# Attention behind the softmax: V's two parts in one stationary block, the division behind the product

## The edit

V's high and low parts go into one tile, v_two: for each pair of heads seven blocks of 32 columns, the first two heads' high parts in blocks 0 and 4, their low parts in blocks 2 and 6, zeros elsewhere. The 128-column window from block 0 gives high part, zeros, low part, zeros for the first head; the one from block 3 gives zeros, high part, zeros, low part for the second; so one matmul puts a head's high-part product into PSUM rows 0 to 63 and the low-part product into rows 64 to 127. pt_hi and pt_lo both stream through it (low x low is now part of the sum); the two 64-row halves are added afterwards into o_raw. The probabilities are no longer divided: N makes, once per four heads, a tile r_wide with the row factor repeated over 32 columns, the new step R transposes it into PSUM, and the new step OT multiplies o_raw with it and splits the result. A pair has its own half of bank 4; the output projection moves from banks 0 and 1 to 2 and 3, and the transposed adjacency from bank 2 to bank 4.

```diff
-    VAL = [0, 128, 224, 352]
-    SLOT = [VAL[j] - HD * j for j in range(PER)]
-    VW = VAL[-1] + HD
+    BLOCKS = 7
+    VW = PAIRS * BLOCKS * HD
+    FIRST = [0, 3 * HD]
...
-        v_hi = sb("v_hi", [P, NT, HC, VW], F32R)
-        v_lo = sb("v_lo", [P, NT, HC, VW], F32R)
+        v_two = sb("v_two", [P, NT, VW], F32R)
+        o_raw = sb("o_raw", [P, HC, N])
+        r_wide = sb("r_wide", [P, HC, NT, P])
...
-        asum = sb("asum", [P, HEADS, NT])
-        esum = sb("esum", [P, HEADS, NT])
-        rsum = sb("rsum", [P, HEADS, NT])
+        asum = sb("asum", [P, HC, NT, PER])
+        esum = sb("esum", [P, HC, NT, PER])
+        rsum = sb("rsum", [P, HC, NT, PER])
...
-                ("lin", 1), ("PV", 2), ("T", 3), ("m", 1, 1), ("m", 1, 2), ("PV", 3), ("T", 4), ("u", 1),
-                ("PV", 4), ("T", 5), ("PV", 5), ("O",), ("ctx", 1), ("AT",),
+                ("lin", 1), ("PV", 2), ("T", 3), ("m", 1, 1), ("m", 1, 2), ("PV", 3), ("T", 4), ("R", 0), ("R", 1),
+                ("u", 1), ("PV", 4), ("T", 5), ("R", 2), ("PV", 5), ("O",), ("ctx", 1), ("AT",),
...
-                ("T", 3), ("m", 1, 1), ("m", 1, 2), ("S", 5), ("PV", 3), ("T", 4), ("T", 5), ("u", 1),
-                ("PV", 5), ("e", 1), ("AT",),
+                ("T", 3), ("m", 1, 1), ("m", 1, 2), ("S", 5), ("PV", 3), ("T", 4), ("OT", 0), ("OT", 1), ("T", 5),
+                ("u", 1), ("PV", 5), ("OT", 2), ("e", 1), ("AT",),
...
-                ("e", 0), ("lin", 0), ("S", 2), ("ctx", 0), ("T", 0), ("z", 0), ("N", 2), ("T", 1), ("S", 3),
-                ("ht", 1), ("S", 4), ("PV", 1), ("T", 2), ("N", 3), ("m", 1, 0), ("lin", 1), ("S", 5), ("T", 3),
-                ("m", 1, 1), ("N", 4), ("m", 1, 2), ("PV", 3), ("T", 4), ("N", 5), ("u", 1), ("T", 5),
-                ("PV", 5), ("e", 1), ("O",), ("ctx", 1), ("LN",),
+                ("m", 0, 1), ("store",), ("m", 0, 2), ("QK", 2), ("S", 1), ("V",), ("u", 0),
+                ("e", 0), ("lin", 0), ("S", 2), ("ctx", 0), ("T", 0), ("z", 0), ("N", 0), ("T", 1), ("S", 3),
+                ("ht", 1), ("S", 4), ("PV", 1), ("T", 2), ("m", 1, 0), ("lin", 1), ("S", 5), ("T", 3),
+                ("N", 1), ("m", 1, 1), ("m", 1, 2), ("PV", 3), ("T", 4), ("OT", 0), ("OT", 1), ("N", 2), ("u", 1),
+                ("T", 5), ("PV", 5), ("OT", 2), ("e", 1), ("O",), ("ctx", 1), ("LN",),
...
+        def v_part(n, part):
+
+            return v_two[:, n, :].rearrange("p (g b w) -> p g b w", b=BLOCKS, w=HD)[:, :, 2 * part:2 * part + 5:4, :]
+
+        def v_src(n):
+            return bank[2 + n][:, 0:H].rearrange("p (g i w) -> p g i w", g=PAIRS, w=HD)
+
+        def per_lane(of, c):
+
+            return of[:, c, :, :].rearrange("p n (j a) -> p (n j) a", a=1).broadcast_to([P, NT * PER, HD])
+
+        def ov(g):
+            return ov_bank[:, g % 2 * N:(g % 2 + 1) * N]
+
+        def r_bank(c):
+
+            return bank[c // 2][:, c % 2 * N:(c % 2 + 1) * N]
...
-                                pe.wait_ge(o_sum, at(ta - 1, 2, u + 1))
+                                pe.wait_ge(o_norm, at(ta - 1, HC, HC))
...
+                        if m < 2 and not first_a:
+                            pe.wait_ge(o_sum, at(ta - 1, NT, m + 1))
                         if m == 0:
-                            if not first_a:
-                                pe.wait_ge(at_done, at(ta - 1, 1, 1))
                             first_hi = ((xt_hi, at(ta, 2, 1)), None, (xt_hi, at(ta, 2, 2)))
                             first_lo = ((xt_lo, at(ta, 2, 1)), None, (xt_lo, at(ta, 2, 2)))
-                        if m == 1 and not first_a:
-                            pe.wait_ge(pt_lo_s, at(ta - 1, HEADS, HEADS))
                         if m == 2 and not first_a:
-                            pe.wait_ge(ot_lo, at(ta - 1, HC, HC))
+                            pe.wait_ge(at_done, at(ta - 1, 1, 1))
...
-                            pe.wait_ge(s_norm, at(ta, HEADS, h + 1))
+                            pe.wait_ge(s_exp, at(ta, 2 * HEADS, 2 * h + 2))
                             if g == 0:
-                                pe.wait_ge(v_lo_s, at(ta, 2 * NT, 2 * i + 2))
...
+                    if name == "R":
+                        c, = arg
+                        pe.wait_ge(s_neg, at(ta, 2 * HEADS, 2 * HEADS))
+                        pe.wait_ge(s_rn, at(ta, HC, c + 1))
+                        for n in range(NT):
+                            mm = pe.transpose(r_bank(c)[:, n * P:(n + 1) * P],
+                                              r_wide[:, c, n, :], ident[:, :])
+                        mm.then_inc(r_full, 1)
                     if name == "PV":
                         g, = arg
-                        c = g // 2
-                        if g % 2 == 0:
-                            if c > 0:
-                                pe.wait_ge(ot_lo, at(ta, HC, c))
-                            else:
-                                pe.wait_ge(qk_lo, at(ta, HC, HC))
+                        if g == 0:
+                            pe.wait_ge(qk_lo, at(ta, HC, HC))
+                        elif g % 2 == 0:
+                            pe.wait_ge(pv_sum, at(ta, HC, g // 2))
                         for i in range(2):
-                            j = 2 * (g % 2) + i
-                            sl = slice(SLOT[j], SLOT[j] + P)
                             pe.wait_ge(pt_hi_s, at(ta, HEADS, 2 * g + i + 1))
+                            two = [v_two[:, kt, BLOCKS * HD * g + FIRST[i]:BLOCKS * HD * g + FIRST[i] + P]
+                                   for kt in range(NT)]
                             for kt in range(NT):
-                                rh = pt_hi[:, 2 * i + kt, :]
-                                pe.matmul(ov_bank[:, 0:N], v_hi[:, kt, c, sl], rh, start=j == 0 and kt == 0, stop=False)
-                                pe.matmul(ov_bank[:, 0:N], v_lo[:, kt, c, sl], rh, start=False, stop=False)
+                                pe.matmul(ov(g), two[kt], pt_hi[:, 2 * i + kt, :], start=i == 0 and kt == 0, stop=False)
                             pe.wait_ge(pt_lo_s, at(ta, HEADS, 2 * g + i + 1))
                             for kt in range(NT):
-                                mm = pe.matmul(ov_bank[:, 0:N], v_hi[:, kt, c, sl], pt_lo[:, 2 * i + kt, :],
-                                               start=False, stop=j == PER - 1 and kt == NT - 1)
+                                mm = pe.matmul(ov(g), two[kt], pt_lo[:, 2 * i + kt, :],
+                                               start=False, stop=i == 1 and kt == NT - 1)
                         mm.then_inc(pv_used, 1)
                     if name == "AT":
-                        pe.wait_ge(pt_lo_s, at(ta, HEADS, HEADS - 1))
+                        pe.wait_ge(pv_sum, at(ta, HC, HC))
                         for J in range(NT):
                             for n in range(NT):
-                                mm = pe.transpose(bank[2][:, J * N + n * P:J * N + (n + 1) * P],
+                                mm = pe.transpose(ov_bank[:, J * N + n * P:J * N + (n + 1) * P],
                                                   adj_in[:, n, J * P:(J + 1) * P], ident[:, :])
                         mm.then_inc(at_full, 1)
                     if name == "O":
-                        pe.wait_ge(s_neg, at(ta, 2 * HEADS, 2 * HEADS))
+                        pe.wait_ge(pt_lo_s, at(ta, HEADS, HEADS))
                         pe.wait_ge(ot_lo, at(ta, HC, HC - 1))
                         for n in range(NT):
-                            o = bank[n][:, 0:H]
+                            o = bank[2 + n][:, 0:H]
                             ns = slice(n * P, (n + 1) * P)
                             bias(o, BO, True)
                             for c in range(HC - 1):
                                 mm3(o, xo_hi[:, c, ns], xo_lo[:, c, ns], w_hi[:, O_, c, :], w_lo[:, O_, c, :],
                                     False, False)
+                        for n in range(NT):
+                            o = bank[2 + n][:, 0:H]
+                            ns = slice(n * P, (n + 1) * P)
                             c = HC - 1
                             pe.wait_ge(ot_hi, at(ta, HC, HC))
                             pe.matmul(o, xo_hi[:, c, ns], w_hi[:, O_, c, :], start=False, stop=False)
...
-                            for a in range(2):
-                                act.activation(v_view(v_hi, n, a), v_src(n, a), ACT.Copy).then_inc(v_hi_s, 1)
+                            act.activation(v_part(n, 0), v_src(n), ACT.Copy).then_inc(v_hi_s, 1)
...
                         c = arg[0] // 2
-                        act.wait_ge(pv_used, at(ta, PAIRS, arg[0] + 1))
-                        if c == 0:
-                            act.wait_ge(v_full, at(ta, NT, NT))
-                        act.activation(xo_hi[:, c, :], ov_bank[:, 0:N], ACT.Copy).then_inc(ot_hi, 1)
+                        act.wait_ge(pv_used, at(ta, PAIRS, 2 * c + 2))
+                        if c == 0 and not first_a:
```

(76 more changed lines are left out.)

## The program it belongs to

```python
scores = jnp.einsum('bqhd,bkhd->bhqk', q, k) * scale + bias      # bias = adj + adj
row_nonzero = jnp.any(scores != 0, axis=-1, keepdims=True)
scores = jnp.where(row_nonzero, scores, -jnp.inf)
p = jax.nn.softmax(scores, axis=-1)
p = jnp.nan_to_num(p)
out = jnp.einsum('bhqk,bkhd->bqhd', p, v).reshape(b, n, h)
return out @ Wo.T + bo
...
x = _layernorm(x + _L0_gnn_ref(x, adj, adj, ...), axis=-1)
x = _layernorm(x + _L1_gnn_ref(x, adj, ...), axis=-1)
```

## Baseline

| | |
|---|---|
| time, median of 3 runs | 2436.58 us (2435.46 to 2438.55) |
| the profiled execution, its span | 2438.0 us |
| TensorE matmuls busy | 2295.3 us, 94%, 16218 instructions |
| VectorE busy | 1713.8 us, 70%, 5479 instructions |
| ScalarE busy | 1483.9 us, 61%, 4831 instructions |
| GpSimd busy | 382.5 us, 16%, 556 instructions |
| chain that ended last | TensorE 82%, VectorE 8%, ScalarE 4% |
| mean granted TensorE clock | 0.986 of full speed |

### Profiler output for the unedited kernel

How to read it: one execution, slowest core, us unless ns; L and a number is a source line. 1 busy time by engine, 2 the same in 40 slices (tenths; PEclk the granted TensorE clock), 3 DMA queues, 4 the chain that set the end, 5 groups by cost and what they waited for, 6 DMA issues and landing times.

```text
span 2438.0 us, 53401 instructions
## 1 busy us (share of the span) xinstructions
PE 2295.3 (94%) x16218; PEld 2117.9 (87%) x16218; DVE 1713.8 (70%) x5479; ACT 1483.9 (61%) x4831; POOL 382.5 (16%) x556
## 2 busy tenths in 40 slices
PE   6899999999999999999999999999999999999985
PEld 5788988988988988988988988988988988988985
DVE  5577777677777677777677777677777677777663
ACT  4556665556665556665556765556765556765551
POOL 0011111111111111111111111111111111111111
PEclk8899999999999999999999999999999999999997
DMA  5111222211222211222211222211222211222100
GB/s 167 46 37 39 62 62 62 46 42 37 62 62 62 46 42 37 62 62 62 46 42 36 62 62 62 46 42 36 62 62 62 47 42 36 62 62 62 38 19 14
DMA packets 132682, 128.45 MB, mean 53 GB/s; under 512 B 22052, under 2 KB 132648, under 8 KB 132648
## 3 DMA queue, kind: packets, MB, share of 16 engines
q1 hardware_dynamic: 132648, 128.03, 21.3%
HBM read 39.86 MB, written 12.58 MB: 22 GB/s over the span
## 4 chain that ended last, share of the span: by engine, by line
PE 82%; DVE 8%; ACT 4%; issue 4%; SPq 1%; POOL 1%; DVEq 0%; DMA 0%; ACTq 0%; POOLq 0%
PE bank L421 11%; PE bank L436 9%; PE bank L422 9%; PE bank L423 9%; PE bank L431 8%; PE bank L432 8%; PE bank L552 5%; PE bank L531 4%; PE bank L440 4%; PE bank L548 4%; PE bank L549 3%; PE bank L516 3%; DVE stat_b L990 1%; PE bank L591 1%; PE bank L648 1%
## 5 line engine op out<-in xcount | busy, mean ns | idle before, releaser
L717 ACT ACTIVATE prob<-prob,nmax 128x256 f32<-128x256 f32 x768 | 380.0, 497 | 0.0
L888 DVE CUSTOM_DVE_ANT_0 prob<-bank,adj_in 128x256 f32<-128x256 f32 x768 | 279.2, 420 | 52.6 <-PE bank L531 38.7
L431 PE MATMUL bank<-h_hi,w_hi 128*128 128x256 f32 x1152 | 296.8, 286 | 16.6 <-ACT h_hi L753 15.0
L712 ACT ACTIVATE junk<-prob 128x256 bf16<-128x256 f32 x768 | 309.7, 407 | 4.5 <-DVE nmax L888 2.8
L1072 POOL TENSOR_TENSOR ex<-ex,adjT 128x256 f32<-128x256 f32 x128 | 93.1, 749 | 1311.3 <-ACT ex L792 1311.3
L432 PE MATMUL bank<-h_hi,w_lo 128*128 128x256 f32 x1152 | 290.0, 281 | 0.0
L775 ACT ACTIVATE m_hi<-bank 128x512 fp32r<-128x512 f32 x192 | 113.8, 593 | 264.0 <-PE bank L436 264.0
L911 DVE TENSOR_TENSOR qk_part<-bank,qk_part 128x512 fp32r<-128x512 f32 x384 | 246.5, 683 | 32.2 <-ACT qk_part L728 28.6
L728 ACT ACTIVATE qk_part<-bank 128x512 fp32r<-128x512 f32 x384 | 206.3, 589 | 102.8 <-PE bank L531 101.6
L905 DVE TENSOR_SCALAR prob<-prob,rsum 128x256 f32<-128x256 f32 x768 | 251.0, 390 | 6.8
L431 PEld LDWEIGHTS bank<-h_hi,w_hi 128*128 128x128 f32 x1152 | 217.9, 189 | 24.4 <-ACT h_hi L753 21.1
(11 more groups left out here) (128 smaller groups left out, 6087.8 us busy)
## 6 DMA issues: line engine op xcount, KB each, us to landing
stack<-qk_part SPq DMA_DIRECT2D x1152, 64.0 KB, 2.0
xin<-in_x_dram SPq DMA_DIRECT2D x32, 384.0 KB, 3.8
x<-in_x_dram SPq DMA_DIRECT2D x32, 384.0 KB, 3.5
out_dram<-cz SPq DMA_DIRECT2D x32, 384.0 KB, 2.6
adj_in<-in_adj_dram SPq DMA_DIRECT2D x32, 256.0 KB, 2.7
prob<-in_L_gnn_Wq_dram SPq DMA_DIRECT2D x3, 192.0 KB, 2.5
prob<-in_L_gnn_Wk_dram SPq DMA_DIRECT2D x3, 192.0 KB, 3.7
prob<-in_L_gnn_Wv_dram SPq DMA_DIRECT2D x3, 192.0 KB, 4.3
```

The source lines that it names most:

```text
L431: pe.matmul(o, lh, rh, start=k == 0, stop=False)
L712: act.activation(junk[:, n, :], prob[:, g % 2, h % 2, n, :], ACT.Abs, accum_out=asum[:, h, n:n + 1]).then_inc(s_abs, 1)
L717: act.activation(p, p, ACT.Exp, bias=nmax[:, h, n:n + 1], scale=-1.0, accum_out=esum[:, h, n:n + 1]).then_inc(s_exp, 1)
L888: dve.tensor_tensor_reduce(prob[:, g % 2, i, n, :], bank[h % 2][:, n * N:(n + 1) * N], adj_in[:, n, :], -2.0, 3.0e38, ALU.add, ALU.min, nm ...
```

## Expected

TensorE was taken to set the pace, busy 2295.3 of 2438.0 us. From 2436.6: 91 off for matmuls, 21 added for transposes, 6 added for waits, 3 off for VectorE's relief, about 2370 us, range 2350 to 2392.

## Timing with the edit

The kernel now needs 6.8% more time.

The kernel after takes 2602.95 us (median of 4 runs, 2602.37 to 2605.05) against 2437.11 us before (4 runs): ratio 1.0681, 95% interval 1.0666 to 1.0696. It is 166 us slower, where 67 us faster was forecast.

The account below looks back on a forecast made before the run.

Parts of the forecast that it names:

- nothing new holds TensorE's queue up at the masking: Steady loop: the change is worth what it takes out of TensorE's queue, if nothing new holds that queue up.
- about 70 us out of TensorE's queue: TensorE's queue: 768 matmuls removed, about 91 us; 192 transposes added, about 21 us; net about 70 us off.
- 6 us of longer waits for low parts: TensorE's waits for the subtraction: two matmuls ahead instead of four expose about 0.2 us more each graph, 6 us.
- the strongest way to slower: Normalisations ahead of second-layer masking (2.6 us) and 2.5 us tail surface as TensorE waits: 5 us a graph, 2527 us; slower 0.03.
- VectorE's total stays well below TensorE's: VectorE loses 251.0 us of multiplications and gains about 150 us of operations; it stays well below TensorE.
- The tail behind the last product: Chain after the last product, about 2.5 us, covered by the output projection running bias and six matmuls first, 2.8 us.
- The prices of the added transposes and the removed matmuls: TensorE: each removed matmul priced at 0.118 us, about 91 us in all; each added transpose at 0.109, about 21 us.

## Review

### Why the prediction was wrong

**The main cause.** Two normalisation steps, for heads 0 to 7, stand in VectorE's fixed order between the low parts of the fifth pair of heads and the second graph layer's masking. With their two round trips to ScalarE and the last row factors behind them, the masking starts 3.0 us after those low parts (1331.13 to 1334.10), and the low parts of the last pair follow behind it. Before the change the masking came 2.2 us earlier, counted from TensorE's product of the fifth pair. TensorE, which had been busy without a break, works only 1.2 of the 4 us from 1332; then its granted clock falls from 1.0 to 0.5 for about 10 us (28 such stretches between 110 and 2350 us, one a graph). With these two steps left out the kernel took 2422.4 us instead of 2602.95, at a mean clock of 0.985 instead of 0.928; with all work kept but the steps placed elsewhere it took 2430.7 us, at 0.983.

**The size, per graph.** 73.1 us became 78.5. The same TensorE queue at full clock is busy 68.8 us where the old one was busy 70.5: 1.7 us saved. The half clock adds 3.9 us (72.7 against 68.8, same instructions), and idle time grows by 3.2 us (2.6 to 5.8). Together 5.4 us, or 172 us over 32 graphs; 166 us were measured over the whole kernel, in which the first and last turns are not full ones.

**The step that failed: that nothing new holds TensorE's queue up at the masking.** The prediction's sum took about 70 us out of TensorE's queue, set 6 us of longer waits for low parts against that, and put the two normalisations ahead of the second layer's masking at nothing. It named them as the strongest way to slower, sized them (2.6 us, plus 2.5 us for the chain behind the last product) and gave slower a chance of 0.03; all that it says against them is that VectorE's total stays well below TensorE's. The total did fall, from 70% to 61% of the span. But TensorE's wait depends on when VectorE reaches one instruction. Of the multiplications that the change took away only the last pair's stood at this place: they and their factors held the masking back for 1.5 us, and the two normalisations and the last row factors now hold it back for 3.0. Before, VectorE was busy 2.00 of the 2 us ahead of the last pair's product (1180 to 1182); that row shows that it had no slack there.

**The clock was missing from every term.** All durations were taken at full clock, also in the prediction's case for slower. That case allowed 5 us of standstill a graph and came to 2527 us; the measured growth of idle time is 3.2 us, less than it allowed, and the 3.9 us of half clock a graph that it left out are what brings the time to 2603. The fall costs more than the standstill that brings it. That the standstill is enough was shown with the old product: four useless additions of 0.556 us each on VectorE ahead of the masking made the kernel before 142 us slower, at a clock of 0.956, half of it idle time and half slower matmuls. The Trainium skill describes this pattern on the page "TensorE: Matmul & The Clock Gate", section "HAM oscillation — how this bites in real kernels": a loop whose TensorE goes idle once a turn, in the page's case for a DMA, has its clock throttled anew in each turn. This case's trace agrees in the pattern, with one stretch at half clock in each graph. It differs in what is waited for, which is VectorE, and in the standstill, which is shorter than the page's and comes in two pieces, of 1.76 and 1.19 us.

**What held.** The new product alone costs nothing in clock: with it, and VectorE on time, the clock was 1.00 inside the loop. The tail behind the last product (halves, add, multiply, copy, subtract) is covered by the reordered output projection as forecast: its last block of matmuls is in no list of TensorE's waits, neither in the slow kernel nor in the two runs at full clock. The prices of the added transposes and the removed matmuls were near: 1.7 us a graph, 54 us in all, against 70 forecast.

**The term that was mis-sized.** Even with the clock up, the full work in the better order gained 0.4% (ratio 0.9963) and not 2.7%. Against before, TensorE is idle 1.3 us more a graph. Two named waits carry it in that run. The first is for the low parts of the probabilities, 52.2 us in 96 waits instead of 29.1 in 33, so 23 us more where the prediction had 6. In one graph, the one wait that there was, at the first pair, grew from 0.86 to 1.10 us, as forecast; but waits of 0.23 us each came up at the second and the last pair, where the trace before has none. The size fits the two matmuls that no longer stand ahead of the low parts, 0.24 us. The second is for the low part of the next graph's input, 23.4 us instead of 1.6, for which the prediction had no term. It fits the projection's new order: both row tiles now end together, so VectorE's residual additions and statistics start together, and from the projection's end to the first matmul on the input's low part it takes 5.9 us (1258.68 to 1264.62) where it took 4.8 (1188.39 to 1193.22). This last link was read from the traces and not tried by a run of its own.

**The wait list misleads here.** The longest new wait was for the row factors, 56.5 us. With their transposes moved behind the product the kernel took 2605.1 us, the same, and 60.6 us turned up at the next two waits. All of them have one origin, a late VectorE: ScalarE, which makes the high parts, waits for it too.

### What to carry to other kernels

When an engine's total goes down, still walk its fixed order up to each point where the bottleneck engine waits for it, and count what the change puts ahead of that point and what it takes away there, round trips included; a total says nothing about one place. Price a once-per-turn standstill of TensorE of 2 to 3 us not by its length but with the stretch at half clock behind it, here 3.9 us on top of about 2. And look at the mean granted clock before reading any wait: 0.928 against 0.986 was the first sign of where the time went.

### What the hardware showed that was not expected

The clock fell without one long standstill. In the kernel after the standstill was in two pieces, the longer one 1.8 us, with two transposes and two matmuls between them, 1.2 us of work in 4 us; the old kernel with the added delay on VectorE had no single wait at that place over 2.3 us and lost its clock in most graphs, but not in all (22 stretches between 110 and 2350 us). Standstills that summed to 0.25 us in 4 us at this place in the kernel before did not bring it down, nor did the 1.10 us at the first pair in the kernel with the normalisations moved. Once down, the clock stayed at half for about 9 us after TensorE was at work again without a break (1336.2 to about 1345), so the whole output projection ran at half speed: a 128x384 matmul in the chain took 0.32 us instead of 0.17.
